# Two products for the narrowest block of scores, and the last shared expert's down products behind two pairs of experts

**Profile.** The page is one execution under the profiler, slowest core; times in us unless marked ns, Lnnn a source line. Parts: engine busy times, 40 slices in busy tenths (PEclk is TensorE's granted clock), DMA queues, the critical chain, the costliest instruction groups (busy, mean ns, idle before and its releaser), DMA issues. The chain is left out here.

```text
span 1480.8 us, 27233 instructions
## 1 busy us (share of the span) xinstructions
PE 1361.3 (92%) x9155; PEld 1201.8 (81%) x9155; DVE 1097.2 (74%) x3547; ACT 837.9 (57%) x2283; POOL 775.2 (52%) x1022
## 2 busy tenths in 40 slices
PE   3899999999999999999999999999999994599960
PEld 2799999999999999999999999999999994454430
DVE  4767686889778977897788778887888776544338
ACT  4666665666666665666666666665666662144334
POOL 2555564546555655565555555565556552345544
PEclk9899999999999999999999999999999997699885
DMA  8100000100010001000100010001000037389866
GB/s 288 49 1 1 15 15 9 33 22 15 2 40 23 15 1 41 23 15 1 41 22 5 12 40 23 1 16 40 23 1 15 26 101 237 104 257 309 254 174 282
DMA packets 49610, 95.97 MB, mean 65 GB/s; under 512 B 4193, under 2 KB 36418, under 8 KB 49474
## 3 DMA queue, kind: packets, MB, share of 16 engines
q1 hardware_dynamic: 43330, 84.80, 17.1%
q0 software_dynamic: 6144, 9.44, 3.1%
HBM read 67.74 MB, written 26.48 MB: 64 GB/s over the span
## 5 line engine op out<-in xcount | busy, mean ns | idle before, releaser
L1494 POOL TENSOR_TENSOR prob<-prob,rinv 128x512 f32<-128x512 f32 (+3 forms) x512 | 366.5, 726 | 350.9 <-DVE rinv L1159 348.0
L870 ACT ACTIVATE prob<-prob,negmax 128x512 f32<-128x512 f32 (+3 forms) x512 | 282.8, 555 | 9.0 <-DVE negmax L1152 8.0
L1481 POOL TENSOR_TENSOR q_l<-q_sum,q_h 128x128 fp32r<-128x128 f32 (+1 forms) x256 | 183.5, 738 | 27.2 <-ACT q_h L850 25.1
L532 PE MATMUL bank_o<-pt_h,v_h 128*128 128x128 f32 (+3 forms) x512 | 179.5, 351 | 0.0
L532 PE MATMUL bank_o<-pt_h,v_l 128*128 128x128 f32 (+3 forms) x512 | 165.2, 323 | 0.0
L532 PE MATMUL bank_o<-pt_l,v_h 128*128 128x128 f32 (+3 forms) x512 | 164.9, 322 | 0.0
L532 PE MATMUL bank_y<-wo_h,o_h 128*128 128x256 f32 x512 | 143.9, 281 | 2.6 <-DVE o_l L1170 2.4
L532 PE MATMUL bank_y<-wo_h,o_l 128*128 128x256 f32 x512 | 143.5, 280 | 0.0
L532 PE MATMUL bank_y<-wo_l,o_h 128*128 128x256 f32 x512 | 143.2, 280 | 0.0
L879 ACT ACTIVATE pt_h<-bank_t 128x512 fp32r<-128x512 f32 (+3 forms) x210 | 90.0, 429 | 84.3 <-PE bank_o L532 66.7
L886 ACT ACTIVATE o_h<-bank_o,bkv_s 128x512 fp32r<-128x512 f32 x128 | 88.0, 688 | 81.2 <-PE bank_o L532 80.8
(11 more groups left out here) (378 smaller groups left out, 4239.0 us busy)
## 6 DMA issues: line engine op xcount, KB each, us to landing
w_gu<-in_w_in SPq DMA_DIRECT2D x32, 704.0 KB
w_dn<-in_w_out SPq DMA_DIRECT2D x32, 352.0 KB
xio<-in_x SPq DMA_DIRECT2D x16, 512.0 KB, 3.9
token_table<-rows SPq DMA_DIRECT2D x8, 640.0 KB, 3.7
ffn_sums<-keys SPq DMA_DIRECT2D x4, 1024.0 KB
x_rows<-xio SPq DMA_DIRECT2D x8, 512.0 KB, 2.9
ffn_sums<-ytr SPq DMA_DIRECT2D x16, 256.0 KB, 2.1
fx<-x_rows SPq DMA_DIRECT2D x8, 512.0 KB
```

Source lines behind the costliest of these rows:

```text
L532: return pe.matmul(o, l, r, start=start, stop=stop, skip_group_check=True)
L870: act.activation(p_, p_, ACT.Exp, bias=negmax[:, r, i:i + 1], scale=-1.0, accum_out=rsum[:, r, i:i + 1]).then_inc(exp_made, 1)
L1481: pool.tensor_tensor(l_[:, cols], q_sum[:, cols], plain(h_)[:, cols], ALU.subtract).then_inc(pos_low, 1)
L1494: pool.tensor_tensor(p_, p_, rinv[:, r, i:i + 1].to_broadcast([P, (i + 1) * P]), ALU.mult).then_inc(prob_made, 1)
```

**Timings so far.**

| what | before |
|---|---|
| median of 3 runs | 1482.34 us (1476.15 to 1488.79) |
| profiled execution | 1482.58 us, span 1480.8 us |
| granted TensorE clock, mean | 0.958 |
| busy: TensorE, VectorE, ScalarE, GpSimd | 1361.3, 1097.2, 837.9, 775.2 us |
| GpSimd's seven gathers ahead of the low parts | issued from 1275.84 to 1284.61 us |
| last down products of the shared expert | 1290.52 to 1296.97 us |
| first and last scatter issued | 1307.29 and 1432.71 us |

**Reference program.**

```python
q = (x @ wq + bq) ; k, v = split(x @ wkv + bkv)       # + positions on q and k
scores = einsum('bgqtd,bgksd->bgqts', q, k) / sqrt(D)
probs = softmax(where(causal, scores, -inf))
x = x + layernorm(einsum('bgqts,bgksd->btgqd', probs, v) @ wo)
h = layernorm(x)
topk_w, topk_idx = top_k(softmax(h @ gate_w.T), 6)
y = sum over chosen experts of topk_w * (silu(h @ w_gate[e]) * (h @ w_up[e])) @ w_down[e]
y = y + (silu(h @ sh_gate.T) * (h @ sh_up.T)) @ sh_down.T
x = x + layernorm(y)
```

**Patch.** The high and low parts of k become one tensor. For the block of 128 queries by 128 keys, one product of the high part of q with both parts of k fills 256 columns, and a second adds the low part of q by the high part of k to the first 128. VectorE adds the second 128 columns to the mask (`narrow_rest`), and later the first 128 columns to that, with the maximum. In VectorE's order the maximum of this block moves behind one subtraction of the previous head.

In the expert part, GpSimd issues two gathers, then the low parts of the last shared expert, then the other gathers. TensorE runs pairs 0 and 1 ahead of the last shared expert's down products, which get two banks of their own names (s1 and f), and ScalarE's order follows. The stores of those products are issued behind the loads of weight pairs 12 and 13.

```diff
+        k_both = place("k_both", [P, 2, NG, T], F32R)
+        k_h, k_l = (k_both[:, s] for s in range(2))
...
+        last_down = [Chan(bank[n], sem(f"down{k}_full"), sem(f"down{k}_taken")) for k, n in enumerate(("s1", "f"))]
...
-            store_ffn(LAST, 0)
-            store_ffn(LAST, 1)
             for j in range(NW, NP):
                 load_pair(j)
+                if j == NW + 1:
+                    store_ffn(LAST, 0)
+                    store_ffn(LAST, 1)
...
+                if i == 0:
+                    mm(bk[:, 0:2 * P].rearrange("p (s k) -> p s k", s=2), q_h[:, r, 0:P], k_both[:, :, g, 0:P], start=True)
+                    mm(bk[:, 0:P], q_l[:, r, 0:P], k_h[:, g, 0:P], stop=True).then_inc(full, 1)
+                    return
...
             for k, n in gates[EARLY:]:
                 gate_up(LAST, k, n)
-            for k in range(2):
-                shared_down(LAST, k)
...
                 expert_out(j)
+                if j == 1:
+                    pe.wait_ge(act_made, 2)
+                    pe.wait_ge(atr_made, 2)
+                    for k in range(2):
+                        shared_down(LAST, k)
...
+            def narrow_rest(n):
+                bk, full, _, u = use("s", n, 0)
+                dve.wait_ge(full, u + 1)
+                dve.tensor_tensor(prob[:, n % 2, 0:P], bk[:, P:2 * P], causal[:, T - P:T], ALU.add).then_inc(rest_made, 1)
...
+                if i == 0:
+                    dve.wait_ge(rest_made, n + 1)
+                    dve.tensor_tensor_reduce(out=prob[:, r, 0:P], in0=bk[:, 0:P], in1=prob[:, r, 0:P],
+                                             scale=-1.0, scalar=BIG, op0=ALU.add, op1=ALU.min,
+                                             accum_out=negmax[:, r, 0:1]).then_inc(taken, 1)
+                    return
...
                 if has(m):
-                    maxima(m, 0)
+                    narrow_rest(m)
                 quiet_step(m, 3)
                 if has(m - 1):
                     turned_low(m - 1, 1)
+                if has(m):
+                    maxima(m, 0)
...
-            for j in range(NX - 1):
+            for j in range(2):
                 gather(j)
             for n in range(NF):
                 for k in range(2):
                     gate_low(LAST, k, n)
+            for j in range(2, NX - 1):
+                gather(j)
```

**Estimate beforehand.** TensorE was taken to bound attention, with scatters and weight traffic limiting the later expert pairs. 1482.3 us less 12.7 in attention and 6 in the expert part gave about 1463.5; expected 1463 us, range 1456 to 1475.

**Effect.** Faster: a run takes 1.3% less time than it did.

| | before | after |
|---|---|---|
| median, first comparison | 1480.96 us (1476.15 to 1488.79, 4 runs) | 1462.47 us (1460.58 to 1469.91, 4 runs) |
| ratio, 95% interval | | 0.9873 [0.9839, 0.9907] |
| profiled execution, span | 1480.8 us | 1459.5 us |
| turn of the slots (end of attention and routing) | 1273.99 us | 1260.35 us |
| from there to the end | 206.8 us | 199.1 us |

The account below looks back on a forecast made before the run.

Parts of the forecast that it names:

- The two terms of the forecast: Attention: one narrow product fewer per head, 12.7 us; the end: two experts run before the down products, 6 us.
- The main cause: Attention: TensorE, busy all 100 us of a stretch, is the limit, so what leaves its order comes off the end.
- The price of a product: Attention: distance between starts, 0.11 us for 256 columns, 0.12 for 128; one of three products goes, 14.7 us over 128 heads.
- The 2 us set aside for a later exponential and fuller heads: Attention: part of the 14.7 us counted as lost, as token-picking heads are fuller and the narrow block's exponential starts later.
- The rival by which VectorE becomes the limit: Every head: added work and later exponential cost 0.3 us, about 38 us; tail gives 6; 1515 us; chance of slower 0.04.
- the 88 that was forecast: Attention: VectorE's share goes from 84% to about 88% of a shorter head, from an extra operation near 0.29 us.
- two experts run in the gap, 7.6 us: Expert part: about two pairs done by 1298, at 3.8 us between pairs, ahead of the down products; counted as 6 us.
- the step ahead of it: Expert part: with two gathers first rather than seven, the subtractions making a_l start some 6 us earlier.
- the last stores would queue behind weight loads and hold the first scatter: Expert part: a loss that, with a low clock, takes something off the 7.6 us.
- scatters and weight loads limit the later pairs: Expert part, later: scatters and weight traffic limit the pairs, so only 6 us are counted.

**Why the prediction was right, and where its reasons were not.**

The time was forecast at 1463 us and came out at 1462.47; a second set of runs of the same kernel gave 1464.85. The two terms of the forecast came out near their size: 13.6 us in attention, where 12.7 were counted, and some 5 us (18.5 - 13.6) in the expert part, where 6 were counted. That the sum fits to within 1 us is luck, as these misses nearly cancel and single runs of the changed kernel lay between 1460.58 and 1469.91 us. The main cause is the one that was named: TensorE's order sets the pace of attention, and one narrow product less in each of 128 heads brings the end of attention and routing (the turn of the slots, the transpose that ends the routing of the last batch) from 1273.99 to 1260.35 us. Putting a third narrow product back, with everything else of the change left in, brought it back to 1274.0 us. That is 13.6 us of the gain; the rest, 2 to 8 us, lies in the expert part.

**The price of a product.** The forecast took 0.115 us from the distance between starts, 14.7 us in all, and gave 2 us of it away to VectorE. Measured were 0.106 us, 13.6 us in all. The 256-column product cost no more than the 128-column one it replaced, as forecast: in the timeline of one head the block takes 0.26 us of TensorE's order, where its three products took 0.37 us. The trace shows weight loads starting 0.11 and 0.12 us apart, each product with its own. The Trainium skill (TensorE: Matmul & The Clock Gate, section LDWEIGHTS) gives the time of a load as its columns over 1.2, in ns, an estimate of 107 ns for 128 columns. The measured 106 ns a product agrees with it, though the trace gives a single load a duration of 0.19 us. No run took out a load and left its product in, so that the load sets the distance is argued and not shown.

**What VectorE pays.** The 2 us set aside for a later exponential and fuller heads are not found: the third product, put back with VectorE's new work left in place, costs as much as the whole change of the scores had saved. Doing VectorE's new operation twice, 128 more operations of 0.272 us, lengthened the stage by 2.1 us; moving only the maximum, with three products, changed nothing (ratio 1.0004). With the new operation in place but the maximum left ahead of the previous head's subtraction, the stage was 3 us longer in one profile, so the later place may have helped; one profile does not settle it. The rival by which VectorE becomes the limit and the time 1515 us was far off: VectorE's busy time in 100 us rose from 84.22 to 85.05 us, and not to the 88 that was forecast. Why it rose by less than the new operation's own duration is open.

**The tail: the size held, the reason was put in the wrong place.** The tail is the time from the turn of the slots to the end. The forecast counted 6 us for two pairs of experts that run in the gap in which TensorE waited for the low parts of the last shared expert's activations, which GpSimd makes, ahead of that expert's down products. The first pair does start earlier, 9.6 rather than 24.0 us behind the turn of the slots. But with GpSimd's new order alone (two gathers ahead of the low parts rather than seven), and the pairs behind the down products as before, the tail took 199.5 us in the profile, against 199.1 and 202.2 us in two profiles of the whole change, and the kernel 1465.47 us against 1462.47 and 1464.85 us. By the fourth pair both orders stand level, 26.9 and 26.2 us behind the slots, against 33.3 us before.

So the step that failed is "two experts run in the gap, 7.6 us": what paid was the step ahead of it, that the low parts no longer wait behind seven gathers. TensorE had waited 11.1 us for them. With two gathers first the down products themselves can begin 10.4 us behind the slots rather than 16.5, and the two pairs only 0.8 us sooner than that, so both parts of the change filled the same gap. From there the down products and three pairs take 16.5 to 16.7 us in each order, whichever of them meets the low granted clock (0.67 and 0.70 in the two windows that hold the pairs, between its levels of 1.2 and 2.4 GHz). What the two pairs would bring with the seven gathers left in front was not run.

**How large the tail's gain is.** From the slots to the end, the four profiles with the old tail took 203.8, 206.8, 207.7 and 219.0 us; the six with the new one (two more of them with VectorE's work doubled or its maximum moved, one with a third product) took 195.6, 198.6, 199.1, 199.6, 202.2 and 202.8 us. Their medians, 207.3 and 199.4 us, are 8 us apart. By medians of runs the expert part alone gave 3 us (ratio 0.9977 [0.9947, 1.0007], which does not exclude none), and put on top of the scores 3 to 10 us (1472.88 and 1467.49 us with the scores alone, 1462.47 and 1464.85 us with both). That it is positive and a few us is as much as the runs say.

**The held first scatter.** The forecast said that the last stores would queue behind weight loads and hold the first scatter, with which GpSimd adds a pair's sums to DRAM. It is held: 32.6 us behind the slots, hardly earlier than the 33.3 us of before, although the pairs come earlier. But not by the queue: issued from ScalarE, the stores still took 5.8 us to land, as against 2.1 us before the change, and the scatter did not move. They run beside weight loads; with GpSimd's order alone, where they go ahead of the loads, they took 2.8 us. The Trainium skill (DMA: Bandwidth & Descriptors, section "Issuing engines are not separate DMA queues") says that DMAs of all issuing engines end on the same 16 DMA engines and interleave there; this run agrees. Nor does the held scatter decide the end: with GpSimd's order alone it was issued at 26.9 us behind the slots, and the tail was no shorter.

**What limits the tail.** That scatters and weight loads limit the later pairs is borne out in part. The DMA engines' share is 0.99 to 1.05 in every window of 10 us from 1300.5 to 1370.5 us of the changed kernel. Eight buffers for the sums of the pairs in place of four took ScalarE's wait for old scatters from 27.8 to 3.2 us, but the kernel only from 1464.85 to 1461.59 us. The fastest version by its ratio has GpSimd's order, no pair ahead of the down products, and eight buffers: 1461.08 us, ratio 0.9832 [0.9799, 0.9866]. In time it stands level with two pairs ahead and eight buffers (1461.59 us).

**What to carry to other kernels.**

Where TensorE's order sets the pace, price a product by the distance between starts and not by its columns alone: here 0.11 to 0.12 us for 128 and for 256 columns, and 0.23 us for 512. Two narrow products with one stationary operand can then be one wide product, if an engine with slack adds the halves. Before work is moved into a gap, ask what made the gap; here it was seven gathers, 8.8 us of GpSimd's order, ahead of a short subtraction, and putting that right gave as much alone as together with work to fill the gap. A stamp between two stages tells what each part of a change brings far more surely than the total, when the last stage varies from run to run.

**What the runs showed that was not expected.**

The attention stage repeats within 2 us (1259.7 to 1261.7 us over eight profiles), while the tail of one and the same program, with the scores changed alone, took 219.0 us in one profile and 207.7 us in another, with DMA engines equally busy (share 0.99) but 259 GB/s in the one and 294 GB/s in the other. With eight buffers and two pairs ahead the six runs lay within 2.7 us, where the kernel with four buffers spread over 5.2 us on the same chip; with eight buffers and GpSimd's order alone they lay within 4.5 us, so that more room takes out some of the spread is not shown.
